# The order of context, head transposes and divisions in the steps of a first cross-attention

## The edit

In each step TensorE makes the context of unit n-1 right behind the scores of unit n+1, and transposes its heads behind the transposed scores of unit n, one step sooner than before. The transposes that turn a finished batch's context (`turned0`, the tile "ct") move ahead of its projection's place and of the transposed scores. ScalarE copies the context (`slots_out`) ahead of the exponential, VectorE divides unit n-1 behind `queries_shifted` and `context0_lo` instead of dividing unit n-2 behind `tops`.

```diff
@@ tile_order
+                if (b := begun(n, 5)) is not None:
+                    order.append(("ct", b))
                 if (b := begun(n, 6)) is not None:
                     order.append(("o", b))
...
                     order.append(("fc2", b, 1))
-                if (b := begun(n, 5)) is not None:
-                    order.append(("ct", b))
@@ ScalarE
+                if 0 < n < NU:
+                    slots_out(n - 1)
                 if n < NU:
                     exps0(n)
-                if 0 < n < NU:
-                    slots_out(n - 1)
@@ VectorE
                 if n + 1 < NU:
                     tops(n + 1)
-                if 1 < n < NU:
-                    contexts0(n - 2)
                 if n + 2 < NU:
                     kq0_lo(n + 2)
...
                 if (b := begun(n, 5)) is not None:
                     context0_lo(b)
+                if 0 < n < NU:
+                    contexts0(n - 1)
...
-                    if n == NU - 1:
-                        contexts0(n - 1)
                     for i in range(NB_FC1):
                         gelu_hi(b, i)
@@ TensorE
                 if n + 1 < NU:
                     scores0(n + 1)
-                if 1 < n < NU:
-                    heads0(n - 2)
+                if 0 < n < NU:
+                    contexts0(n - 1)
                 if n + 2 < NU:
                     kq0(n + 2)
...
+                if (b := begun(n, 5)) is not None:
+                    turned0(b)
                 if (b := begun(n, 6)) is not None:
                     projected0(b)
                 if (b := begun(n, 7)) is not None:
                     first_norm(1, b)
                 if n < NU:
                     keyed0(n)
-                if 0 < n:
-                    contexts0(n - 1)
+                if 0 < n < NU:
+                    heads0(n - 1)
                 if n + 1 < NU:
                     shifts0(n + 1)
                 if (b := begun(n, 8)) is not None:
                     first_fc2(b, 1)
-                if (b := begun(n, 5)) is not None:
-                    turned0(b)
...
                         first_fc1(b, i)
-                        if n == NU - 1 and i == 0:
-                            heads0(n - 1)
```

## The computation

```python
x = layer_norm(hidden_states, ln1_w, ln1_b)
q = (x @ q_w + q_b).reshape(B, LQ, H, HD).transpose(0, 2, 1, 3)
k = (encoder_hidden_states @ k_w + k_b).reshape(B, LK, H, HD).transpose(0, 2, 1, 3)
v = (encoder_hidden_states @ v_w + v_b).reshape(B, LK, H, HD).transpose(0, 2, 1, 3)
scores = jnp.einsum('bhqd,bhkd->bhqk', q, k) * scale
scores = jnp.where(mask, scores, mask_value)
attn = jax.nn.softmax(scores, axis=-1)
out = jnp.einsum('bhqk,bhkd->bhqd', attn, v)
out = out.transpose(0, 2, 1, 3).reshape(B, LQ, D)
out = out @ cproj_w + cproj_b
hidden = out + residual
y = layer_norm(hidden, ln2_w, ln2_b)
y = jax.nn.gelu(y @ fc_w + fc_b, approximate=True)
y = y @ proj_w + proj_b
return residual + y
```

## Baseline

| | |
|---|---|
| time, median of 3 runs | 881.65 us |
| the profiled execution | 879.85 us, span 878.0 us |
| mean granted TensorE clock | 0.992 |
| TensorE busy (PE) | 816.1 us, 93% |
| VectorE busy (DVE) | 601.7 us, 69% |
| ScalarE busy (ACT) | 531.6 us, 61% |
| GpSimd busy (POOL) | 360.2 us, 41% |
| chain that ended last | PE 74%, DVE 12%, ACT 5%, issue 5%, POOL 3% |

### One profiled run, no edit

The page is one execution under the profiler, slowest core; times in us unless marked ns, Lnnn a source line. Parts: engine busy times, 40 slices in busy tenths (PEclk is TensorE's granted clock), DMA queues, the critical chain, the costliest instruction groups (busy, mean ns, idle before and its releaser), DMA issues.

```text
span 878.0 us, 18161 instructions
## 1 busy us (share of the span) xinstructions
PE 816.1 (93%) x6140; PEld 727.8 (83%) x6140; DVE 601.7 (69%) x1169; ACT 531.6 (61%) x1229; POOL 360.2 (41%) x534
## 2 busy tenths in 40 slices
PE   5789988987999999999999887999999999999798
PEld 4567776775999899899889866998999899898688
DVE  6777776365776777677677765766876777677754
ACT  4565464545865776586577556774865776586432
POOL 4362132664433543443365445434433543443500
PEclk9899999999999999999999999999999999999999
DMA  5620001100101100010130000100101100010000
GB/s 167 215 78 1 1 2 37 50 13 0 49 13 37 38 25 26 19 41 12 37 132 25 25 13 25 37 14 25 49 14 37 36 24 24 24 38 1 1 25 25
DMA packets 17785, 31.89 MB, mean 36 GB/s; under 512 B 2481, under 2 KB 6066, under 8 KB 17202
## 3 DMA queue, kind: packets, MB, share of 16 engines
q1 hardware_dynamic: 17138, 26.77, 9.9%
q10 hardware_dynamic: 576, 4.19, 1.2%
HBM read 29.91 MB, written 1.05 MB: 35 GB/s over the span
## 4 chain that ended last, share of the span: by engine, by line
PE 74%; DVE 12%; ACT 5%; issue 5%; POOL 3%; DMA 0%; ACTq 0%; DVEq 0%; POOLq 0%
PE ps_proj L1474 14%; PE ps_proj L1476 14%; PE ps_proj L1475 14%; PE ps_trans L1509 6%; PE ps_score L1474 4%; PE ps_score L1475 4%; PE ps_score L1476 4%; PE ps_ctx L1474 3%; PE ps_ctx L1475 3%; PE ps_ctx L1476 3%; DVE shift L1108 3%; DVE stats L954 1%; PE ps_score L1597 1%; POOL x_sb L469 1%; PE ps_score L1609 1%
## 5 line engine op out<-in xcount | busy, mean ns | idle before, releaser
L478 POOL TENSOR_SCALAR probs<-probs,rden 128x256 f32<-128x256 f32 x256 | 119.5, 479 | 233.8 <-DVE rden L1006 233.2
L662 ACT ACTIVATE probs<-ps_score,nmax 128x257 f32<-128x257 f32 x256 | 118.2, 471 | 4.5 <-DVE nmax L1000 4.5
L449 POOL TENSOR_TENSOR w_lo<-w_raw,w_hi 128x512 fp32r<-128x512 f32 x72 | 93.3, 1298 | 61.4 <-ACT w_hi L629 61.4
L903 ACT ACTIVATE pt_hi<-ps_trans 128x512 fp32r<-128x512 f32 x128 | 76.9, 600 | 49.6 <-PE ps_trans L1509 49.3
L1414 DVE TENSOR_TENSOR pt_lo<-ps_trans,pt_hi 128x512 fp32r<-128x512 f32 x128 | 87.6, 685 | 23.4 <-ACT pt_hi L903 23.4
L1000 DVE TENSOR_REDUCE nmax<-ps_score 128x2 f32<-128x514 f32 x128 | 86.6, 677 | 4.1 <-POOL x_sb L469 4.0
L1474 PE MATMUL ps_proj<-ht_hi,w_lo 128*128 128x512 f32 (+1 forms) x196 | 80.2, 409 | 7.2 <-DVE ht_lo L994 4.2
L1509 PE MATMUL ps_trans<-ident,probs 128*128 128x128 f32 x512 | 77.1, 273 | 4.9 <-DVE pt_lo L1414 4.6
L1474 PE MATMUL ps_score<-kt_hi,qt_lo 128*128 128x258 f32 x256 | 72.9, 285 | 5.3 <-DVE qt_lo L1369 3.9
L750 ACT ACTIVATE v_hi<-tmp 128x512 fp32r<-128x512 f32 x64 | 40.4, 632 | 61.4 <-DVE tmp L1180 61.4
L1474 PE MATMUL ps_ctx<-pt_hi,v_lo 128*128 128x256 f32 x256 | 74.4, 291 | 0.7 <-DVE cx_lo L1380 0.7
(11 more groups left out here) (190 smaller groups left out, 2488.6 us busy)
## 6 DMA issues: line engine op xcount, KB each, us to landing
w_raw<-in_weights SPq DMA_DIRECT2D x86, 256.0 KB, 2.7
vrow<-in_vrows ACTq DMA_DIRECT2D x2, 1024.0 KB, 5.3
x_sb<-in_x SPq DMA_DIRECT2D x4, 256.0 KB, 3.6
ct_raw<-in_ctxt SPq DMA_DIRECT2D x4, 256.0 KB, 3.9
vtmp<-in_vrows ACTq DMA_DIRECT2D x1, 1024.0 KB, 7.1
xn<-in_vrows ACTq DMA_DIRECT2D x1, 1024.0 KB, 8.0
rows<-in_rows SPq DMA_DIRECT2D x1, 640.0 KB, 4.0
out<-x_sb SPq DMA_DIRECT2D x2, 256.0 KB, 2.2
```

What stands on the lines that cost most here:

```text
L449: nc.gpsimd.tensor_tensor(w_lo[:, c:c + UNIT], w_raw[:, u % RING, :], w_hi[:, c:c + UNIT].bitcast(f32), ALU.subtract).then_inc(w_lo_ready, 1)
L478: last = nc.gpsimd.tensor_scalar(e, e, rden[:, n % LIVE, c:c + 1], 1.0, ALU.mult, ALU.mult)
L662: last = nc.scalar.activation(probs[:, n % LIVE, c, 0:width], score_banks(n, width)[:, c, :], ACT.Exp, bias=nmax[:, n % LIVE, c:c + 1], ac ...
L903: nc.scalar.activation(pt_hi[:, n % 2, :], ps_trans[:, :], ACT.Copy).then_inc(A.pt_hi, 1)
```

## Timing with the edit

New time over old: 1.0143, so slower.

The changed kernel takes 894.04 us (median of 6 runs, 891.03 to 902.05) against 881.94 us (879.98 to 884.11) of the kernel before: a ratio of 1.0143 (95% interval 1.0097 to 1.0189), slower by about 12 us. The profiled execution has a span of 889.2 us against 878.0 us, +11.2 us.

A forecast was written before the change was run, and what follows sets the result against it. It took the first attention to be held by a ring on one score buffer: scores, maximum, transposed scores, exponential. Gains of 2 us against losses of 2.5 us gave 882.2 us, range 878.0 to 886.0 us.

The forecast's parts named there:

- The early turn: First attention, once in four steps: the 0.60 us turn of the context moves into TensorE's window under VectorE's maximum.
- expected losses: First attention: late exponentials in plain steps and steps with a layer norm, put at 2.5 us against gains of 2 us.
- the slowest case: All 15 steps pay 0.3 us on ScalarE, the turned context 0.60 us three times, no gains: 6.3 us, so 888.0 us.
- Contexts no longer wait for a division: First attention, a gain: no wait for a division of the same step, which cost 1.02 us once and some more elsewhere.
- The last two steps have no projection under the maximum: Last two steps of the first attention: the context is free in TensorE's first window, about -0.5 us each.
- A plain step loses 0.3 us on ScalarE: First attention: the exponential starts about 0.3 us late; over three to five such steps +1 to +1.5 us.
- the two with a norm 0.4 us each: First attention, the two steps with a layer norm ahead of the exponential: +0.4 us each.
- In steps full of products of the MLP gains and losses cancel: First attention: MLP products hold TensorE in both windows, and what one gains the next gives back.
- the sum: First attention: gains of 2 us against losses of 2.5 us, with 882.2 us expected for the kernel.

## Looking back

### Why the prediction was wrong

The main cause of the loss is one of the parts that the change moved along: the transposes that turn a finished batch's context, put ahead of the transposed scores. The kernel before with this alone moved took 887.6 us against 881.9 us (ratio 1.0073), and the changed kernel with it alone put back took 885.1 us against its 894.0 us (ratio to before 1.0021 in place of 1.0143). A stretch named 5 to 6 below runs from the start of VectorE's maximum over the scores in step 5 to that in step 6.

1. *The early turn: no cost of its own in the expected losses, and 0.60 us of TensorE time each in the slowest case.* This is the step that failed. It looked at the work and not at where the result is put: one of two halves of ps_proj, which the keys and queries of the same step hold until ScalarE has copied them and VectorE has subtracted them. TensorE waited 1.62 us (step 5) and 1.12 us (step 9) for that with the transposed scores behind it. With the turn put back the stretches 5 to 6 and 9 to 10 fell by 2.17 and 1.78 us (11.15 to 8.98, 10.92 to 9.14 us).

2. *Contexts no longer wait for a division.* The 1.02 us wait of step 5 did go. But VectorE's division now stands behind its part of the turned context, and the contexts of steps 6, 10 and 14 waited 1.10, 1.09 and 1.10 us for it. With the division one place sooner the kernel took 887.1 us. The prediction counted the wait that went and not the three that came.

3. *The last two steps have no projection under the maximum, about 0.5 us back each.* From the maximum of step 14 to the exponential of step 15 they lost 2.94 us. In step 14 the context came late for the division, and then TensorE ran at half clock for about 6 us. With the division one place sooner and at full clock this stretch took 8.93 us against 9.04 us before, so the gain is 0.1 us and not 1. Step 14 has no keys and queries to make, but it has the output projection of a batch, 12 products, in that place.

4. *A plain step loses 0.3 us on ScalarE, the two with a norm 0.4 us each.* From maximum 3 to 4 this held, with 0.28 us; from 4 to 5 it was 0.57 us at full clock, in the changed kernel with the turn put back. For the steps with a norm it was too small: the stretches 6 to 8 and 10 to 12 grew by 1.44 and 1.07 us. The waits for the division are worth about 0.96 us of each (22.27 to 21.31 and 21.32 us without them), ScalarE's copy of the context ahead of the exponential 0.27 and 0.25 us.

5. *In steps full of products of the MLP gains and losses cancel.* There was a gain: 0.78 and 0.76 us in stretches 8 to 9 and 12 to 13, and it stayed when the early turn was put back (10.04 us in both stretches).

6. *The clock was not in the sum.* The mean granted clock of a whole execution was 0.989 over 19 runs of the kernel before and 0.984 over 6 of the changed kernel, where the runs go from 891.0 us at 0.987 to 902.1 us at 0.975. Multiplying each run's time by its granted clock gives an estimate of the time at full clock, as if all of it went with the clock: 872.5 us before, 880.1 us changed, 875.3 us with the early turn put back. By it the waits are worth about 7.6 us, 4.8 of them from the turn and 2.8 from the rest, and about 4.5 us of the 12 are clock. The clock's part may be smaller: fitted over the runs of one kernel, 0.01 of clock went with 4.3 us before and 8.1 us in the changed kernel, not 8.8 us, so the 0.0054 between them are 2 to 5 us. With the early turn alone the estimate is 877.5 us against 872.6 us, also 4.9 us, but made up of other waits, one of 1.48 us in step 13 among them, so it does not confirm the 4.8 us.

What pulled the clock down is not settled. The Trainium skill, in "TensorE: Matmul & The Clock Gate", Part 1, says that "the default state is throttled, and activity releases the throttle". The trace of the changed kernel bears this out only in part. At step 14 TensorE was busy 0.93 and 0.98 us in the two stretches of 2 us ahead of the drop, but with 0.97 and 0.98 us at 66 to 70 us the clock stayed full. At step 4, with 0.68 us busy in the 2 us ahead, the clock fell, and with 0.70 us at the same place it stayed full in the execution with the turn put back, whose lists differ only from step 5 on. With eight more transposes put where TensorE had stood idle behind the exponential the changed kernel took 892.7 us, with drops elsewhere. The waits are shown as causes; that fewer of them keep the clock up is only what the runs have in common (0.990 with the turn put back, 0.988 with the division sooner), and the changed kernel with the added transposes had 0.988 with all its waits for the turn and the division.

### What to carry to other kernels

Before moving work sooner on an in-order engine, ask which buffer its result goes to and who holds it at the new place: a piece of 0.6 us put ahead of the chain cost about 2 us there, because its buffer still had to be read by two engines one behind the other, while at its old place that reading was over when TensorE came to it, and the chain did not stand behind it. Price every moved instruction by the release that it waits for, and do the same for whoever waits for its result. When a change moves several pieces together, time the smallest one alone too, and read its waits again there: here that one carried most of the loss, and what the change was named after cost 0.2%, but alone the piece also waited where the whole change did not. One trace of each kernel is not enough to say where the clock falls: a drop at step 4 went away with an edit that acts only behind it.

### What the runs showed of the hardware

In the first attention TensorE was busy 129.84 us of 150 before and 122.35 us after (from 20 to 170 us), and in both the granted clock fell to half for some 3 to 6 us at two or three places, which were not the same in the profiled executions of the kernels. At the lower level the context's 16 products took 1.93 us in place of 1.07 us. The runs of the changed kernel lie up to 11 us apart (891.0 us at a mean clock of 0.987, 902.1 us at 0.975).

VectorE's subtraction of 128x8 elements behind the maximum took 0.17 us in most steps and 1.19 to 1.22 us in step 5 of all eight kernels, each time ending within 0.05 us of GpSimd's subtraction on 128x512 elements (in the changed kernel 63.55 and 63.52 us). Why is not shown.
